# A gated recurrence whose memory row goes from 48 to 40 elements, with two more matmuls ahead of the low half of the state

### What is the reference?

```python
def step(h, x_t):
    fused = sigmoid(concat([x_t, h]) @ w_W + w_b)
    hidden_state, output_state = split(fused, 2)          # reset gate, update gate
    memory_state = x_t @ wx_W + wx_b + hidden_state * (h @ wh_W + wh_b)
    h_new = output_state * h + (1.0 - output_state) * tanh(memory_state)
    return (h_new, h_new)
# result: x + all h_new
```

### What was edited?

The second output tile keeps three columns an element (high, low, candidate). The first has two: its low products are added to the column of the high ones. A batch column thus has five slots: 0 and 1 of the first tile, 2, 3 and 4 of the second, and the row has 8 x 5 = 40 elements. In exchange, the first tile's high-weight products are two matmuls for the high half (before the wait for the low half, now behind 14 matmuls) and two for the low half (behind it), where two matmuls took both halves. The patterns of the reset sigmoid's output, of the tanh's input and output and of the candidate's copy have one dimension more. The last update matmul writes 8 columns instead of the 32 that the other update matmuls write (four times the same 8).

```diff
-    MEMORY = 3
+    SLOTS = 5
+    HIDDEN_SLOT = (0, 2)
+    CANDIDATE_SLOTS = slice(1, SLOTS, 3)
+    ROW = SLOTS * B
...
-        HIDDENS = GROUP * MEMORY * G
+        HIDDENS = GROUP * ROW
...
+        def candidates(row):
+            return row.rearrange("p (b s) -> p b s", s=SLOTS)[:, :, CANDIDATE_SLOTS].rearrange("p b o -> p o b")
+
+        def by_tile(columns):
+            return columns.rearrange("p (o b) -> p o b", o=KC)
...
-                nc.scalar.activation(bank_c[par][:, 2:HIDDENS:MEMORY], bank_c[par][:, HIDDENS:HIDDENS + GROUP * G], ACT.Copy
-                                     ).then_inc(candidate_copied, 1)
+                rows = bank_c[par][:, 0:HIDDENS].rearrange("p (t b s) -> p t b s", b=B, s=SLOTS)[:, :, :, CANDIDATE_SLOTS]
+                sums = bank_c[par][:, HIDDENS:HIDDENS + GROUP * G].rearrange("p (t o b) -> p t b o", o=KC, b=B)
+                nc.scalar.activation(rows, sums, ACT.Copy).then_inc(candidate_copied, 1)
...
-                    nc.scalar.activation(reset_row[:, 2::MEMORY], gate_sums(bank_r[par], sg), ACT.Sigmoid, scale=to_one
-                                         ).then_inc(memory_operands, 1)
+                    nc.scalar.activation(candidates(reset_row[:, :]), by_tile(gate_sums(bank_r[par], sg)), ACT.Sigmoid,
+                                         scale=to_one).then_inc(memory_operands, 1)
...
-                    nc.scalar.activation(mix_row[:, 1::MIX], memory[:, 2::MEMORY], ACT.Tanh, scale=to_one
+                    nc.scalar.activation(by_tile(mix_row[:, 1::MIX]), candidates(memory), ACT.Tanh, scale=to_one
                                          ).then_inc(candidate_ready, 1)
...
-                                if (gate, half) != (R, low):
+                                last_update = (gate, half, o, kc) == (Z, low, KC - 1, KC - 1)
+                                if (gate, half) != (R, low) and not last_update:
                                     to, moving = four_sums(gate, par, sg, o), four_times(moving)
...
-                    def hidden_products(part, halves):
-
-                        for o in range(KC):
-                            for kc in range(KC):
-                                columns = slice(kc * B, (kc + 1) * B)
-                                moving = pairs[:, q, :, columns] if halves == 2 else high(q)[:, columns]
-                                to = hidden_sums(par, sg, o, halves) if halves == 2 else hidden_sums(par, sg, o, 1)[:, 0, :]
-                                last = nc.tensor.matmul(to, weights(ws, part, kc, C, o), moving, start=False, stop=True,
-                                                        skip_group_check=True)
+                    def hidden_product(part, o, half):
+
+                        for kc in range(KC):
+                            if half == both:
+                                to, moving = hidden_sums(par, sg, o, HALVES), pairs[:, q, :, kc * B:(kc + 1) * B]
+                            else:
+                                to, moving = hidden_sums(par, sg, o, 1)[:, 0, :], half_columns(half, q, kc)
+                            last = nc.tensor.matmul(to, weights(ws, part, kc, C, o), moving, start=False, stop=True,
+                                                    skip_group_check=True)
                         return last
 
                     pe.wait_ge(high_ready, t + (s + 1))
                     state_products(R, 1, high)
                     state_products(R, 0, high)
-                    hidden_products(1, 1)
+                    for o in range(KC):
+                        hidden_product(1, o, high)
+                    hidden_product(0, 0, high)
                     pe.wait_ge(low_ready, t + (s + 1))
                     state_products(R, 0, low).then_inc(reset_summed, 1)
-                    hidden_products(0, 2).then_inc(memory_operands, 1)
+                    hidden_product(0, 0, low)
+                    hidden_product(0, 1, both).then_inc(memory_operands, 1)
                     state_products(Z, 1, high)
                     state_products(Z, 0, high)
                     state_products(Z, 0, low).then_inc(update_summed, 1)
```

More of the change, by code:

```diff
@@ L74, in gated_recurrence @@
         pairs = sb("pairs", [P, 2, HALVES, G], fp16)
-        reset_row = sb("reset_row", [P, MEMORY * G], fp32)
+        reset_row = sb("reset_row", [P, ROW], fp32)
         warm = sb("warm", [P, 1], fp32)
@@ L101, in gated_recurrence @@
         bank_memory = pb("bank_memory")
-        memory = bank_memory[:, 0:MEMORY * G]
+        memory = bank_memory[:, 0:ROW]
         bank_mix = pb("bank_mix")
@@ L168, in split_input @@
                                     ALU.subtract).then_inc(input_split[g], 1)
-        HIDDENS = GROUP * MEMORY * G
+        HIDDENS = GROUP * ROW
         def memory_sums(par, sg):
-            return bank_c[par][:, sg * MEMORY * G:(sg + 1) * MEMORY * G]
+            return bank_c[par][:, sg * ROW:(sg + 1) * ROW]
+        def candidates(row):
+            return row.rearrange("p (b s) -> p b s", s=SLOTS)[:, :, CANDIDATE_SLOTS].rearrange("p b o -> p o b")
+        def by_tile(columns):
+            return columns.rearrange("p (o b) -> p o b", o=KC)
         def gate_sums(bank, sg):
@@ L288, in _ @@
             act.reg_load(to_minus_one, back[0:1, 1:2].bitcast(int32))
-            act.wait_ge(rows_filled, 4)
+            act.wait_ge(rows_filled, 5)
             act.wait_ge(candidate_summed, 1)
@@ L328, in _ @@
             nc.vector.memset(bank_z[1][:, GROUP * G:], 0.0).then_inc(rows_filled, 1)
-            nc.vector.memset(reset_row[:, 0::MEMORY], 0.0).then_inc(rows_filled, 1)
-            nc.vector.memset(reset_row[:, 1::MEMORY], 1.0).then_inc(rows_filled, 1)
+            for tile in HIDDEN_SLOT:
+                nc.vector.memset(reset_row[:, tile::SLOTS], 0.0).then_inc(rows_filled, 1)
+            nc.vector.memset(reset_row[:, HIDDEN_SLOT[1] + 1::SLOTS], 1.0).then_inc(rows_filled, 1)
             def top(column, words, reduced):
@@ L429, in weights @@
                 return w[:, part, kc, c:c + P]
+            both = None
             def half_columns(half, q, kc):
@@ L454, in hidden_sums @@
             def hidden_sums(par, sg, o, halves):
-                v = memory_sums(par, sg).rearrange("p (o b k) -> p o k b", o=KC, k=MEMORY)
-                return v[:, o, 0:halves, :]
+                v = memory_sums(par, sg).rearrange("p (b s) -> p s b", s=SLOTS)
+                return v[:, HIDDEN_SLOT[o]:HIDDEN_SLOT[o] + halves, :]
             def group_sums(bias_of, par, o):
                 if bias_of == HIDDEN:
-                    v = bank_c[par][:, 0:HIDDENS].rearrange("p (t o b k) -> p t o b k", o=KC, b=B, k=MEMORY)
-                    return v[:, :, o, :, 0]
+                    v = bank_c[par][:, 0:HIDDENS].rearrange("p (t b s) -> p t b s", b=B, s=SLOTS)
+                    return v[:, :, :, HIDDEN_SLOT[o]]
                 bank, start = (bank_c[par], HIDDENS) if bias_of == CANDIDATE else ((bank_r, bank_z)[bias_of][par], 0)
@@ L504, in _ @@
             summed_tops(state_bounds[:, 0:1], slice(2, 3), False).then_inc(bounded, 1)
-            pe.wait_ge(rows_filled, 4)
+            pe.wait_ge(rows_filled, 5)
             pe.wait_ge(tops_ready, 2 * KC + 1)
```

### What does the profiler show before the change?

How to read it: one execution, slowest core, us unless ns; L and a number is a source line. 1 busy time by engine, 2 the same in 40 slices (tenths; PEclk the granted TensorE clock), 3 DMA queues, 4 the chain that set the end, 5 groups by cost and what they waited for, 6 DMA issues and landing times.

```text
span 880.9 us, 51393 instructions
## 1 busy us (share of the span) xinstructions
PE 747.0 (85%) x21320; PEld 618.0 (70%) x21320; DVE 577.5 (66%) x3230; ACT 398.9 (45%) x2188; POOL 10.1 (1%) x25
## 2 busy tenths in 40 slices
PE   4888888888888888888888888888888888888887
PEld 3777777777777777777777777777777777777776
DVE  6666666666666666666666666666666666666665
ACT  4444444444444444444444444444444444444444
POOL 4000000000000000000000000000000000000000
PEclk9999999999999999999999999999999999999999
DMA  2000000000000000000000000000000000000000
GB/s 93 4 12 12 12 12 12 0 12 12 12 12 0 12 12 12 12 11 1 12 12 12 12 0 12 12 12 12 10 2 12 12 12 12 0 12 12 12 6 6
DMA packets 10232, 10.28 MB, mean 12 GB/s; under 512 B 1264, under 2 KB 9712, under 8 KB 10224
## 3 DMA queue, kind: packets, MB, share of 16 engines
q1 hardware_dynamic: 9936, 10.10, 3.6%
q10 hardware_dynamic: 288, 0.07, 0.0%
HBM read 5.97 MB, written 4.19 MB: 12 GB/s over the span
## 4 chain that ended last, share of the span: by engine, by line
PE 61%; ACT 17%; DVE 16%; issue 6%; DMA 0%; ACTq 0%; DVEq 0%
PE bank_r L548 30%; PE bank_z L548 18%; DVE highs L404 16%; PE bank_c L559 12%; ACT bank_mix L303 10%; ACT bank_mix L307 7%; DVE tops L333 0%; DMA h_sb<-h 0%; PE bank_c L489 0%; PE bank_z L489 0%; PE bank_r L489 0%; ACT wi L282 0%; DVE powers L340 0%; ACT xsplit L261 0%; DVE shrink L343 0%
## 5 line engine op out<-in xcount | busy, mean ns | idle before, releaser
L548 PEld LDWEIGHTS bank_r<-highs,ws 128*128 128x128 f16 x4096 | 136.6, 96 | 247.6 <-DVE highs L404 247.5
L548 PE MATMUL bank_r<-highs,ws 128*128 128x32 f16 x4096 | 189.4, 181 | 119.0 <-DVE highs L404 119.0
L399 DVE TENSOR_TENSOR_SCAN bank_memory<-reset_row,bank_c 128x48 f32<-128x48 f32 x512 | 134.0, 262 | 175.4 <-ACT reset_row L299 175.4
L404 DVE TENSOR_TENSOR_SCAN highs<-bank_mix,carry 128x48 f16<-128x48 f32 x512 | 131.3, 257 | 120.1 <-ACT bank_mix L307 120.1
L323 ACT ACTIVATE carry<-carry 128x16 f32<-128x16 f32 x512 | 116.0, 226 | 204.2 <-DVE carry L406 198.6
L548 PE MATMUL bank_z<-highs,ws 128*128 128x32 f16 x4096 | 181.5, 180 | 0.0
L299 ACT ACTIVATE reset_row<-bank_r 128x16 f32<-128x16 f32 x512 | 98.5, 192 | 153.4 <-PE bank_r L548 153.4
L451 PE MATMUL bank_z<-ws 128*128 128x384 f16 x512 | 166.4, 325 | 0.0
L548 PEld LDWEIGHTS bank_z<-highs,ws 128*128 128x128 f16 x4096 | 139.1, 95 | 0.0
L303 ACT ACTIVATE bank_mix<-bank_z 128x16 f32<-128x16 f32 x512 | 86.0, 168 | 112.3 <-PE bank_z L548 112.3
L548 PE MATMUL bank_r<-pairs,ws 128*128 128x8 f16 x2048 | 130.4, 169 | 0.0
(11 more groups left out here) (74 smaller groups left out, 683.5 us busy)
## 6 DMA issues: line engine op xcount, KB each, us to landing
X<-x SPq DMA_DIRECT2D x33, 128.0 KB, 2.1
y<-X SPq DMA_DIRECT2D x32, 128.0 KB, 1.7
ws<-w_state SPq DMA_DIRECT2D x2, 384.0 KB, 3.7
wi<-w_input SPq DMA_DIRECT2D x2, 384.0 KB, 5.1
bias<-bias ACTq DMA_DIRECT2D x1, 64.0 KB, 4.2
h_sb<-h ACTq DMA_DIRECT2D x1, 8.0 KB, 3.5
```

Source lines behind the costliest of these rows:

```text
L399: nc.vector.tensor_tensor_scan(memory, reset_row[:, :], memory_sums(par, sg), 0.0, ALU.mult, ALU.add).then_inc(memory_ready, 1)
L404: nc.vector.tensor_tensor_scan(highs[:, new, :], mix_row, carry[:, q, :], 0.0, ALU.mult, ALU.add).then_inc(high_ready, 1)
L548: last = nc.tensor.matmul(to, weights(ws, part, kc, gate, o), moving, start=False, stop=True, skip_group_check=True)
```

### How fast was the old version?

| | |
|---|---|
| median of 3 runs | 882.6 us (882.36 to 882.66) |
| profiled execution | 882.65 us, span 880.9 us |
| steps | 512 |
| TensorE matmul busy | 747.0 us (85%), 21320 matmuls |
| VectorE busy | 577.5 us (66%) |
| ScalarE busy | 398.9 us (45%) |
| granted TensorE clock | 1.0 (2.4 GHz) |
| chain that ended last, by engine | PE 61%, ACT 17%, DVE 16%, issue 6% |

### What was predicted before the run?

The prediction took the delay from one state to the next, through two nearly level branches meeting at the tanh, as the bound. It took 10 ns a step, 512 x 10 ns = 5 us, giving 877.6 us, range 872 to 884.

### What happened to the run time?

Change in run time: -0.34%.

The changed kernel takes 879.4 us (median, 879.29 to 880.37) against 882.6 us: ratio 0.9966, 95% interval 0.9955 to 0.9976. That is 3.2 us, or 6.3 ns a step. It is inside the predicted range and on the forecast side; the forecast gain was 5 us.

The account below looks back on a forecast made before the run.

Parts of the forecast that it names:

- reset branch: In each step, the path of reset sums, sigmoid and VectorE's memory scan to the candidate's tanh on ScalarE.
- What bounds the step: A chain of 512 dependent steps of about 1.69 us; in each, two nearly level branches meet at the candidate's tanh.
- update branch: In each step, the path of the last update matmul, then its sigmoid, to the candidate's tanh on ScalarE.
- The two additional matmuls are free: Ahead of the low half on TensorE: two more matmuls take 50 ns of a 60 ns gap, free, just.
- strongest way to a slower time: The 14 matmuls outlast the low half: if they, or the patterns, cost 10 ns net a step, 888 us; slower 0.10.
- The scan's eight elements: VectorE's memory scan covers 40 instead of 48 elements, at most 2.5 ns each: 10 to 20 ns gained.
- The last update matmul's 7 ns: Last update matmul, before the update sigmoid: 8 columns take 169 ns against 176, gaining 7 ns.
- the smaller of the two gains: At the tanh: of scan gain and update matmul gain, the smaller counts if both bind, somewhat more if the scan alone does.
- The access patterns "may cost a few ns": Two-level access patterns of the sigmoid and the tanh: may cost a few ns.

### Why was the prediction right, and its gain too large by half?

The main cause of the gain: the step waits for the reset branch, and there the memory scan over 40 elements takes 246 ns instead of 262. Of these 16 ns the reset sigmoid gives back 9 (201 ns against 192), because of where its new output pattern writes. The tanh starts 7.3 ns earlier, the step is 6.7 ns shorter, and 512 steps make 3.4 us; measured were 882.6 and 879.4 us. (A step of the kernel before takes 1.683 us; the prediction's 1.69 is slightly too long, and none of its terms uses it.)

**What bounds the step: right, but left open between two branches.** The prediction saw two branches end at the tanh nearly level, and did not choose. Only the reset branch binds: with the last update matmul at 32 columns again the changed kernel took 879.2 us instead of 879.4, and with that matmul alone cut to 8 columns the kernel before took 882.6 us instead of 882.6. The trace of the kernel before had the answer: the tanh starts 35 ns after the memory scan's end (34 ns in the changed kernel), and VectorE's other release of ScalarE shows the same delay (counted from the start of the step's first state scan, the second one ends at 404 ns, and the copy that waits for it starts at 438). The distance from the update sigmoid to the tanh is 109 ns before, and 101 ns with the 32 columns put back, so 109 was not ScalarE's least distance: the update branch had at least 8 ns of slack. The profile's own chain misleads here. In the kernel before it passes from the update sigmoid (L303) to the tanh (L307) and never names the memory scan (`--critical`, start us, us, what):

```profile
502.07 0.17 ACT bank_mix L303
502.24 0.12 ACT bank_mix L307
502.36 0.02 issue
502.38 0.27 DVE highs L404
```

The tanh overlaps the sigmoid ahead of it on the same engine, and no idle time shows before it; followed to the letter, this chain says that the update branch binds, which the two runs just named refute.

**The two additional matmuls are free: right.** The weight load behind the wait for the low half starts at 667.6 ns of the step in both kernels, and 12 ns of the gap are left. With two further matmuls ahead of it (16 instead of 14) the start moved by 38 ns and the kernel took 901.3 us instead of 879.4. That the matmuls outlast the low half was the prediction's strongest way to a slower time, and the margin was indeed less than one load of 25 ns.

**The scan's eight elements, "10 to 20 ns": right.** It is 16 ns, 2.0 an element. With the row padded back to 48 elements the changed kernel took 887.2 us, 7.8 us more. VectorE's plain subtraction of two tensors, in the kernel before (`--lines --by-form`):

```profile
L412 DVE TENSOR_TENSOR pairs<-carry,highs 128x16 f16<-128x16 f32 x512 | 89.9, 176 | 0.0
...
L419 DVE TENSOR_TENSOR xsplit<-xsplit 128x128 f32<-128x128 f32 x64 | 18.2, 284 | 0.0
```

128 elements took 284 ns and 16 took 176. Though the types differ, that gives an estimate of 1.0 ns an element, so a scan costs about twice that. The Trainium skill, "DVE: opcode table, instruction layouts, handler registers and perf-mode slots", section "Datapath and trigger behaviour", says that the built-in scan program "runs at half throughput"; the two rates here agree.

**The last update matmul's 7 ns: off the path.** With 8 columns instead of 32, its sigmoid starts 9.5 ns earlier, and the tanh does not start sooner for it. The sum took 10 ns a step, a little more than the smaller of the two gains; the smaller one counts only if both branches bind, which they did not.

**The access patterns "may cost a few ns": the term that was mis-sized.** The extra cost of the new patterns stood in the text but not in the sum, and it takes 9 of the 16 ns back. Without it the gain would have been about 16 ns a step, above the 10 that were forecast; with it, it is 6.7. That the forecast of 5 us came as near as it did is in part luck: an uncounted cost and a scan gain above the assumed 10 ns partly cancelled. That the cost depends on the order in which the sigmoid walks its elements is shown: with the same elements read and written batch column by batch column, in output steps of 12 and 8 bytes, the sigmoid of the changed kernel took 188 ns and the kernel 872.8 us. And in the kernel before, the same sigmoid made to jump 96 bytes forth and 84 back took 199 instead of 192 ns, and the kernel 886.7 us instead of 882.8 on the same chip.

What fits all five layouts is a count of the times that the walk enters another 16-byte stretch of the row: 10 times, 188 ns; 12 times, 192 ns; 16 times, 199 (twice) and 201 ns, so about 2 ns each. The Trainium skill, "SBUF — State Buffer", section "Specifications (TRN2)", gives 16-byte cachelines in which "each cross to a new line pays a penalty"; the times agree with that. The count is a fit and not a proof: the length of the output's steps (8 and 12 bytes, 12, and 20 or more) puts the times in nearly the same order, the address of the tile was not read out, and the 2 ns between the layouts with 16 entries are not explained. The two reordered runs also changed the order in which the PSUM input is read; at 16 entries either reading order gave 199 ns (the row padded to 48 elements reads tile by tile, the run with the 96-byte jumps alternates), so no cost of the reading order shows there.

### What carries over to other kernels?

Where two branches meet nearly level, find the one that binds from the delay between the last producer's end and the consumer's start: a delay that is constant (34 ns here) and equals the same pair of engines' delay elsewhere marks it, whatever the profile's chain says, and only gains on that branch count. When a layout is made denser, price the strided writes of every operation on the chain: the order of a 16-element walk was worth 13 ns a step, nearly as much as leaving out a sixth of the scan's elements (16 ns). Matmuls put into a gap are free up to the gap and cost in full beyond it (here 12 ns of gap were left, and 50 ns of loads delayed the step by 38 at their end), so measure the gap in loads before filling it.

### What did the runs show of the hardware that was not expected?

- ScalarE's time for one and the same 128 x 16 sigmoid from PSUM to SBUF depends on the order and spacing of its elements: 188, 192 and 199 to 201 ns. The tanh, whose input pattern changed in the same way but which reads and writes PSUM, stayed at 168 ns.
- A VectorE scan costs 2.0 ns an element (262 ns at 48, 246 at 40), so each unused column of a scanned row costs about twice what it costs a plain subtraction (176 ns at 16, 284 at 128).
- TensorE's loads stood 23 to 25 ns apart whether the matmul moved 8, 16 or 32 columns; two more matmuls for 8 columns each moved the last load ahead of the wait from 630 to 681 ns.
